# Convolution products of full width instead of half width, in a retimed list of side products (selective scan, attention and experts on one core)

**Trace summary.** The page is one execution under the profiler, slowest core; times in us unless marked ns, Lnnn a source line. Parts: engine busy times, 40 slices in busy tenths (PEclk is TensorE's granted clock), DMA queues, the critical chain, the costliest instruction groups (busy, mean ns, idle before and its releaser), DMA issues. The chain is left out here.

```text
span 1844.2 us, 20638 instructions
## 1 busy us (share of the span) xinstructions
PE 1690.1 (92%) x7760; PEld 743.2 (40%) x7760; DVE 1407.7 (76%) x1990; ACT 1043.2 (57%) x1308; POOL 517.8 (28%) x292
## 2 busy tenths in 40 slices
PE   5888888998877889899999999999999889999997
PEld 3343443442423323233333333333332556666665
DVE  2779988888899688688888888888883345555555
ACT  3777677778756217566666666666668422222221
POOL 2656777967988542000000000000000100000000
PEclk9899999999999769899999999999999879999999
DMA  2000000100110224211111111111000000000000
GB/s 71 1 1 1 0 1 0 47 0 0 38 34 1 80 48 116 45 27 27 27 27 27 27 27 27 27 27 27 1 1 1 1 1 1 6 7 12 6 6 12
DMA packets 32364, 38.64 MB, mean 21 GB/s; under 512 B 7040, under 2 KB 19592, under 8 KB 32264
## 3 DMA queue, kind: packets, MB, share of 16 engines
q1 hardware_dynamic: 32264, 37.31, 8.9%
HBM read 26.94 MB, written 9.96 MB: 20 GB/s over the span
## 5 line engine op out<-in xcount | busy, mean ns | idle before, releaser
L1300 DVE TENSOR_REDUCE mpiece<-banks 128x1 f32<-128x512 f32 x1024 | 640.1, 682 | 97.3 <-PE banks L1138 94.3
L1266 ACT ACTIVATE probs<-psS 128x1024 f32<-128x1024 f32 x512 | 496.3, 1021 | 244.7 <-PE psS L1154 244.3
L459 POOL TENSOR_TENSOR state<-state,cbc 128x1024 f32<-128x1024 f32 x128 | 319.6, 2504 | 123.7 <-DVE state L872 101.4
L872 DVE TENSOR_TENSOR_SCAN state<-dA,psB 128x1024 f32<-128x1024 f32 x128 | 292.5, 2285 | 3.8
L1164 PE MATMUL banks<-probs,vq 128*32 128x512 f32 x2048 | 274.7, 607 | 0.0
L1138 PE MATMUL banks<-k_stack,q_stack 96*128 96x512 bf16 x768 | 267.1, 387 | 4.2 <-DVE mpiece L1300 3.9
L566 PE MATMUL psY<-state,ident 128*128 128x512 f32 x512 | 253.2, 619 | 8.6 <-POOL state L459 7.9
L1154 PE MATMUL psS<-q_stack,k_stack 128*128 128x512 bf16 x768 | 228.8, 381 | 7.6 <-DMA q_stack<-m_parts 6.9
L1599 ACT ACTIVATE gate<-psA 128x512 f32<-128x512 f32 x128 | 76.3, 597 | 254.9 <-PE psU L1571 254.9
L1080 POOL COPY vq<-v_all 128x256 f32<-128x256 f32 x16 | 6.3, 400 | 647.4 <-PE banks L1164 647.3
L1636 DVE TENSOR_TENSOR hT<-gate,psU 128x512 f32<-128x512 f32 x128 | 87.9, 687 | 119.7 <-ACT gate L1599 119.7
(11 more groups left out here) (209 smaller groups left out, 1692.2 us busy)
## 6 DMA issues: line engine op xcount, KB each, us to landing
q_stack<-scratch SPq DMA_DIRECT2D x108, 64.0 KB
k_stack<-scratch SPq DMA_DIRECT2D x108, 64.0 KB
scratch<-parts SPq DMA_DIRECT2D x36, 128.0 KB
early<-scratch SPq DMA_DIRECT2D x72, 64.0 KB
out<-xs SPq DMA_DIRECT2D x8, 256.0 KB, 2.3
scratch_v<-conv_w SPq DMA_DIRECT2D x6, 256.0 KB, 2.0
v_all<-scratch_v SPq DMA_DIRECT2D x3, 512.0 KB, 4.2
scratch<-attn SPq DMA_DIRECT2D x4, 256.0 KB
```

What stands on the lines that cost most here:

```text
L459: nc.gpsimd.tensor_tensor(state[:, j % STATES, :], state[:, j % STATES, :], cbc[:, j % CSLOTS, :], ALU.mult).then_inc(hc_ready, 1)
L872: nc.vector.tensor_tensor_scan(state[:, j % STATES, :], dA[:, j % SLOTS, :], psB[:, j % 2, :], 0.0, ALU.mult, ALU.add).then_inc(scans, 1)
L1266: nc.scalar.activation(probs[:, u % 2, pair, :], psS[:, pair, :], ACT.Exp, scale=SCALE).then_inc(exp_done, 1)
L1300: nc.vector.reduce_max(mpiece[:, i % 2, n:n + 1], next_slot(), AX).then_inc(slot_emptied, 1)
```

**Timings so far.**

| what | value |
|---|---|
| time, median of 3 (lowest to highest) | 1845.97 us (1844.98 to 1847.9) |
| profiled execution: time, span | 1845.97 us, 1844.2 us |
| mean granted TensorE clock, share of full | 0.953 |
| scan steps in the trace | 128, the first starts at 57.7 us, the last at 608.4 us |
| 92 to 540 us: PE, DVE, ACT, POOL busy | 385, 396, 329, 342 us of 448 us |
| whole span: PE, DVE, ACT, POOL busy | 92%, 76%, 57%, 28% |

**Reference program.**

```python
xr = x @ in_w.T
xx, res = jnp.split(xr, 2, axis=-1)          # 256 channels each
xx = transpose(xx)                            # b, d, l
xx = conv_general_dilated(xx, conv_w, padding=[(D_CONV - 1, 0)], feature_group_count=D_INNER) + conv_b   # 4 taps
xx = silu(xx)
x_dbl = einsum('bdl,kd->blk', xx, xproj_w)
delta, B, C = split(x_dbl, [8, 24])
delta = softplus(delta @ dt_w.T + dt_b)
# state[l] = exp(delta * A) * state[l-1] + delta * B * xx, 16 states per channel;  y = sum_n state * C
y = selective_scan(xx, delta, A, B, C, D)
y = y * silu(transpose(res))
return transpose(y) @ out_w.T
```

**Patch.** The convolution product covers 512 positions instead of 256: 4 products per batch instead of 8, each 4 matmuls of 512 columns into a whole bank, emptied by one copy. The list of side products is laid out anew: convolutions at steps 2, 3, 8 and 9, outputs at 4 and 5, gates at 6, 7, 10 and 11, rows at 14 and 15, delta at 17, 18, 20 and 21. The steps of SiLU (8, 12 for 10, 15), softplus (19, 22 for 22, 24), of the split of B and C, of the GpSimd work on du and delta, of the first half's gate (23 for 19) and of three of the norm steps follow.

```diff
--- before.py
+++ after.py
@@ -251,15 +251,14 @@
 
         PRODUCTS = {
             0: (("turn", 0),), 1: (("turn", 1),),
-            2: (("conv", 0, 0),),
-            3: (("out", 0),), 4: (("out", 1),),
-            5: (("conv", 0, 1),), 6: (("conv", 0, 2),), 7: (("conv", 0, 3),),
-            8: (("gate", 0, 0),), 9: (("gate", 0, 1),),
-            10: (("conv", 1, 0),), 11: (("conv", 1, 1),), 12: (("conv", 1, 2),), 13: (("conv", 1, 3),),
-            14: (("gate", 1, 0), ("gate", 1, 1)),
-            17: (("rows", 0),), 18: (("rows", 1),),
-            20: (("delta", 0, 0),), 21: (("delta", 0, 1),),
-            22: (("delta", 1, 0),), 23: (("delta", 1, 1),),
+            2: (("conv", 0, 0),), 3: (("conv", 0, 1),),
+            4: (("out", 0),), 5: (("out", 1),),
+            6: (("gate", 0, 0),), 7: (("gate", 0, 1),),
+            8: (("conv", 1, 0),), 9: (("conv", 1, 1),),
+            10: (("gate", 1, 0),), 11: (("gate", 1, 1),),
+            14: (("rows", 0),), 15: (("rows", 1),),
+            17: (("delta", 0, 0),), 18: (("delta", 0, 1),),
+            20: (("delta", 1, 0),), 21: (("delta", 1, 1),),
             25: (("rturn", 0),), 26: (("rturn", 1),),
             27: (("q", 0),), 28: (("q", 1),),
             29: (("k", 0),), 30: (("k", 1),),
@@ -278,21 +277,20 @@
 
             return LAST_PRODUCTS if b == B - 1 else PRODUCTS
 
-        TURN, ROWS, EARLY = 1, 18, 4
-        OUT, RTURN, KS = (4, 4), (26, 23), (30, 27)
-        TAPPED = HB // 2
+        TURN, ROWS, EARLY = 1, 15, 4
+        OUT, RTURN, KS = (5, 4), (26, 23), (30, 27)
         FIRST = [psC[:, 0], psC[:, 1], psB[:, 0, 0:HB], psB[:, 0, HB:L]]
         STEPS, LAG = NH2 * NS, 2
 
-        SILU_AT, SOFT_AT = (10, 15), (22, 24)
-        ADD_1, GATE_1, ADD_0, GATE_0 = 1, 2, 17, 19
-        SPLIT, DU_AT = (20, 21, 22), (24, 28)
+        SILU_AT, SOFT_AT = (8, 12), (19, 22)
+        ADD_1, GATE_1, ADD_0, GATE_0 = 1, 2, 17, 23
+        SPLIT, DU_AT = (16, 17, 18), (21, 25)
 
 
         NORM_X = (3, 4, 6)
-        NORM_Y = ((7, 8, 10), (7, 8, 10))
-        NORM_F = ((14, 15, 17), (13, 14, 16))
-        NORM_R = ((20, 20, 23), (18, 18, 20))
+        NORM_Y = ((9, 10, 12), (7, 8, 10))
+        NORM_F = ((15, 16, 19), (13, 14, 16))
+        NORM_R = ((21, 21, 23), (18, 18, 20))
         SUBTRACT = ({29: (0, 0), 30: (0, 1), 0: (1, 2), 1: (1, 3)}, {26: 0, 27: 1, 28: 2, 29: 3})
         MIDDLE = ({30: (0, 0), 31: (0, 1), 1: (1, 2), 2: (1, 3)}, {27: 0, 28: 1, 29: 2, 30: 3})
         LOWEST = ({31: (0, 0), 0: (1, 1), 2: (1, 2), 4: (1, 3)}, {29: 0, 30: 1})
@@ -497,9 +495,9 @@
                     elif what == "conv":
 
                         h, c = at
-                        pe.wait_ge(bank_used, emptied_by(b - 1, TURN) - NB + c // 2 + 1)
+                        pe.wait_ge(bank_used, emptied_by(b - 1, TURN) - NB + c + 1)
                         for t in range(KC):
-                            last = nc.tensor.matmul(bank[:, 0:TAPPED], tap_w[:, t, h * P:(h + 1) * P], xnT[:, c * TAPPED + t:(c + 1) * TAPPED + t],
+                            last = nc.tensor.matmul(bank, tap_w[:, t, h * P:(h + 1) * P], xnT[:, c * HB + t:c * HB + t + HB],
                                                     start=(t == 0), stop=(t == KC - 1))
                     elif what == "gate":
                         h, c = at
@@ -613,7 +611,7 @@
                         h, c = at
                         if b >= 2:
                             act.wait_ge(yz_ready, (b - 1) * NH2)
-                        last = nc.scalar.activation(xx[:, b % 2, h, c * TAPPED:(c + 1) * TAPPED], bank[:, 0:TAPPED], ACT.Identity, bias=conv_b[:, h:h + 1])
+                        last = nc.scalar.activation(xx[:, b % 2, h, half(c)], bank, ACT.Identity, bias=conv_b[:, h:h + 1])
                     elif what == "gate":
                         h, c = at
                         last = nc.scalar.activation(sres[:, b % 2, h, half(c)], bank, ACT.Copy)
```

**After the run.** The edit cost 0.53% of the run time.

The changed kernel takes 1856.07 us (1854.76 to 1858.08), the kernel before in the same series 1846.1 us: ratio 1.0053, 95% interval 1.004 to 1.0066, so about 10 us slower. The profiled execution has a span of 1853.7 us against 1844.2 us.

A forecast was written before the change was run, and what follows sets the result against it. VectorE and TensorE run side by side; VectorE stalls only where several heavy TensorE steps follow each other. Per batch +3, +0.5, -2, -1 us, three times, less perhaps 1 us of prologue: +2 us, 1848 us, 1838 to 1858 in 8 of 10.

The forecast's parts named there:

- the packed front: Steps 2 to 5: TensorE 23.6 us against 19.9 before, with adjacent full-width convolutions; about 3 us of new stall a batch.
- The wait at step 17: VectorE's 5 us wait at step 17 was to shrink to 2 or 3 us, counted as -2 us a batch.
- four bank hand-overs: Convolution copies: four fewer a batch save ScalarE 1.4 us; TensorE feels about 0.3 us each, 1 us a batch.
- The rival that the forecast gave to the other side: Long convolution under SiLU and table loads, wait at step 17 gone: 3 us a batch saved, 1838 us; faster 0.26.
- sum of +2 us: Whole kernel: about +0.5 to +1 us a batch, three times, with perhaps 1 us back from the first batch's prologue.

**Why the forecast had the direction and missed the size.**

The forecast was 1848 us, slightly slower, with 1838 to 1858 us as range; measured were 1856.07 us against 1846.1 us, 10 us slower.

**The main cause.** The changed list puts the row products, and the chain that hangs on them (delta, softplus, split, du), three steps earlier, ahead of the add of step 17 which waits for TensorE's state sums. Up to that add VectorE waits for TensorE (42 us in three batches of the kernel before, against 7 us behind it), so there TensorE and ScalarE's copies for it limit; behind it VectorE limits. With only that chain put back where it was, and the full-width convolutions, the packed front, SiLU, gate and norms left as changed, the kernel took 1841.65 us, 14.4 us less than the changed one. Over three batches the time from a batch's first scan to the start of the add fell from 255.3 to 240.0 us, and the rest from 181.2 to 179.2 us. A step of TensorE with rows takes 5.6 us against 2.6 us without, so two of them ahead of the add are 6 us a batch, 18 us in three; 15.3 us of that came back. Some 11 us of it are VectorE's waits, at the split (3.3, 3.3 and 2.5 us in the three batches of the changed kernel) and for later B tiles; most of the rest is the first subtraction of the split, which the change had put ahead of the add. The chain moved as one, so the runs do not part the rows' own place from that of the split or of du; that the rows carry most of it rests on the traces.

**The wait at step 17.** The forecast counted 2 us a batch of gain there, since SiLU and the norm's GpSimd work had moved away. This is the step that failed. It named the rows that now stand ahead of the add, and gave them no price; at 5.6 us for a TensorE step with rows and 2.6 us for one without, they cost 6 us a batch. The wait of 4.5 to 5.4 us (14.8 us in three batches) turned into 9.0 us at the split and longer waits for B tiles, and the time from a batch's first scan to the add went from 249.6 to 255.3 us, with none of the gain of 2 us a batch. Nor does moving the second SiLU away from the add save its stall: before, TensorE waited 3.3 us for ScalarE and then made a state sum in 3.6 us; in the changed kernel the pair is 2.3 and 3.5 us (batch 1), three steps earlier and still ahead of the add.

**Longer VectorE operations.** These were not in the forecast at all. The gate at step 23 lasted 2.5 to 2.7 us for 1.2 us and the cast at step 17 1.8 us for 0.7 us, and each began beside a GpSimd product that was already running; VectorE was busy 8.0 us longer for the same work. Behind the add the changed kernel takes 5.8 us more than the kernel before over three batches, with the same 7 us of waits. With the norm put back alone the kernel took 1853.73 us; with the gate also moved to where it lasted 1.2 us, 1855.33 us; with the cast moved too, 1852.11 us. So they are a part of the loss of 2 to 4 us, and 1.2 us saved on the gate can be lost again at once, where GpSimd's queue is late and TensorE idles for it.

**The packed front.** The forecast gave 3 us a batch to adjacent full-width convolutions. It priced both output steps at 5.5 us; only the first took that, the second 4.6 us, and in the changed kernel both took 4.6 us. Steps 2 to 5 of TensorE thus took 21.8 us for 19.7 us before (batch 1), not 23.6 for 19.9. New stalls of that kind appeared (2.7 us at step 5 of the first batch, 2.9 us at steps 5 to 7 of the third, none in the second), but they were no cause: with the convolutions apart again and all else as changed the kernel took 1854.7 us, and VectorE waited 42.9 us for B tiles, as in the changed kernel. With front and SiLU as changed and all from the rows on put back it took 1840.77 us, as the full width alone in the old list. So TensorE's work ahead of the add counted here, and the order of its convolutions did not (1854.7 us for 1856.07 us).

**The width itself.** The forecast gave it 1 us a batch for four bank hand-overs. It took the 0.47 us of a half-width copy for a fixed cost, but that is the whole copy: eight of them are 3.8 us and four wide ones of 0.68 us are 2.7 us, so ScalarE saves 1.0 us a batch, not 1.4. With the full width alone, in the old list, the kernel took 1840.52 us against 1847.03 us, a ratio of 0.9966 (0.9952 to 0.998): some 6 us in all, twice the 3 us counted. The time up to the same add fell from 249.6 to 242.9 us over three batches. The rival that the forecast gave to the other side, 1838 us, would have been nearly right for a change of width alone, and in part by the way it named, the long convolution under SiLU and its table loads: TensorE's wait behind the first SiLU fell by 1.5 us in each batch (2.85 to 1.36 us in batch 1), 4.5 us in all, and in batch 1 the state sum behind it took 1.88 us instead of 3.32 us. The hand-overs and this overlap came together, and no run parts them. The changed kernel has the overlap too (1.36 us in batch 1); its list costs more than it gains.

The 10 us are thus about 6 us gained by the width and 15 to 16 us lost by the list. Over three batches the changed kernel is 12.4 us longer up to the add than the full width in the old list (255.3 for 242.9 us), and 4.4 us longer behind it (181.2 for 176.8 us). The forecast's range held 1856 us because it was wide; its sum of +2 us left out the price of the rows and the longer VectorE operations.

**What to carry to other kernels.**

Before moving work in a software pipeline, mark the waits at which one engine's backlog is handed to another, and sum the work of the limiting engine up to each: here work moved from behind such a wait to ahead of it was paid nearly in full (15.3 of 18 us), while reordering the convolutions within one side moved stalls and saved next to nothing. When a list of side work is laid out anew together with a change of tile size, time the size in the old list first; here it was a gain that the new list hid. Read also the mean duration of the same operation before and after: a VectorE operation that got twice as long by its place alone shows as busy time, not as a wait.

**What the runs showed of the hardware.**

- A VectorE product of two SBUF operands that began while GpSimd's product ran ended 1.1 us behind it and so took 2.47 us for 1.2 us; begun 0.23 us ahead of the GpSimd product, it took 1.2 us and the GpSimd product 3.19 us for 2.36 us. In both cases the one that began second was the long one. In the second case GpSimd's product had waited 1.08 us for the scan just ahead of the gate, and the gate began first.
- After 2.5 us of idleness TensorE's next state sum took 3.78 us for 1.88 us, at a granted clock of 0.50 (1.2 GHz), and VectorE's next B tile came 4.2 us late.
- With a wait of 1.36 us behind the first SiLU instead of 2.85 us, TensorE's next state sum took 1.88 us instead of 3.32 us (batch 1, full width alone and the kernel before).
